# A two-expert router's dispatch with 16 bit one-hots, the choice moved into the router loop, the expert bias added in the blocks, the last sum on two engines

**Profile.** How to read it: one execution, slowest core, us unless ns; L and a number is a source line. 1 busy time by engine, 2 the same in 40 slices (tenths; PEclk the granted TensorE clock), 3 DMA queues, 4 the chain that set the end, 5 groups by cost and what they waited for, 6 DMA issues and landing times.

```text
span 1283.9 us, 16351 instructions
## 1 busy us (share of the span) xinstructions
PE 773.4 (60%) x4119; PEld 532.3 (41%) x4119; DVE 816.5 (64%) x2345; ACT 521.2 (41%) x1133; POOL 645.5 (50%) x668
## 2 busy tenths in 40 slices
PE   3558888886674100003488276776675788778770
PEld 1124344433343100003356254555332778777760
DVE  2898988897633188888323388999324644444437
ACT  3347666665466100000133047777332114444440
POOL 1899999999844000000576423444210017777770
PEclk9779999999786555555599689997887559999995
DMA  2956555644100600000510300000100001111117
GB/s 94 217 128 157 131 115 125 148 110 88 66 1 20 168 0 0 0 0 0 162 46 33 88 1 1 1 1 1 33 25 9 1 11 43 47 49 48 48 48 198
DMA packets 68044, 79.00 MB, mean 62 GB/s; under 512 B 7400, under 2 KB 42608, under 8 KB 67984
## 3 DMA queue, kind: packets, MB, share of 16 engines
q1 hardware_dynamic: 61328, 64.66, 20.6%
q0 software_dynamic: 6656, 13.64, 3.5%
HBM read 31.16 MB, written 13.57 MB: 35 GB/s over the span
## 4 chain that ended last, share of the span: by engine, by line
POOL 34%; issue 21%; DVE 18%; PE 17%; ACT 4%; DMA 4%; SPq 1%; DVEq 1%; POOLq 0%; ACTq 0%
POOL x_rows L1923 6%; POOL top_d L1933 5%; POOL decays L1824 4%; DVE hid L1621 4%; POOL arena L1824 3%; POOL arena L1815 3%; POOL R L1828 3%; POOL norm_rs L1803 3%; PE ps L919 3%; PE ps L968 2%; POOL R L1876 2%; POOL moe_d L1893 2%; DVE X L1778 1%; POOL rstd L477 1%; PE ps L815 1%
## 5 line engine op out<-in xcount | busy, mean ns | idle before, releaser
L1923 POOL DMA_INDIRECT x_rows<-y_d,hid x72 | 79.3, 1102 | 113.1 <-DVE hid L1741 91.5
L1876 POOL DMA_INDIRECT R<-tokens_d,routed_token x32 | 31.1, 972 | 208.9 <-DVE routed_token L1548 200.0
L800 PE MATMUL ps<-digits,count 128*128 128x16 f16 x56 | 10.9, 195 | 141.9 <-DVE xT L1477 141.9
L1125 ACT ACTIVATE xT<-ps,vectors 128x512 f32<-128x512 f32 x8 | 6.2, 776 | 221.0 <-PE ps L825 221.0
L1338 DVE TENSOR_TENSOR_SCAN decay_rows<-ps,decay_rows,arena 128x512 f32<-128x512 f32 x64 | 81.1, 1269 | 15.0 <-POOL arena L1815 15.0
L1040 ACT ACTIVATE xn<-R,norm_nb,norm_rs 128x128 f32<-128x128 f32 x160 | 64.8, 481 | 58.0 <-POOL norm_nb L1807 58.0
L1621 DVE RECIPROCAL hid<-hid 128x512 f32<-128x512 f32 (+3 forms) x32 | 83.1, 2619 | 7.5 <-ACT hid L1175 7.2
L1907 POOL TENSOR_TENSOR hid<-hid 128x512 f32<-128x512 f32 (+3 forms) x48 | 47.9, 998 | 77.9 <-DVE hid L1621 51.3
L1338 DVE TENSOR_TENSOR_SCAN decay_rows<-ps,arena 128x512 f32<-128x512 f32 x64 | 77.3, 1208 | 13.2 <-POOL arena L1815 13.2
L1933 POOL DMA_INDIRECT top_d<-x_rows,hid x72 | 71.6, 994 | 28.0 <-issue 20.4
L1234 ACT ACTIVATE hid<-ps,k_slots 128x128 f32<-128x128 f32 x288 | 81.9, 374 | 2.6 <-PE ps L990 2.6
(11 more groups left out here) (266 smaller groups left out, 2103.8 us busy)
## 6 DMA issues: line engine op xcount, KB each, us to landing
moe_w<-v_sb SPq DMA_DIRECT2D x128, 256.0 KB, 5.0
X<-in_L_attn_x_dram SPq DMA_DIRECT2D x4, 512.0 KB, 6.4
moe_w<-in_L_ffn_w_dram SPq DMA_DIRECT2D x8, 256.0 KB, 4.7
moe_w<-in_L_ffn_w_dram SPq DMA_DIRECT2D x1, 2048.0 KB, 9.9
tokens_d<-R SPq DMA_DIRECT2D x1, 2048.0 KB, 8.7
decay_rows<-in_L_ffn_W_dram SPq DMA_DIRECT2D x1, 2048.0 KB, 10.4
R<-moe_d SPq DMA_DIRECT2D x4, 512.0 KB, 6.1
y_d<-xn SPq DMA_DIRECT2D x8, 256.0 KB, 2.3
```

Source lines behind the costliest of these rows:

```text
L1923: nc.gpsimd.indirect_dma_start(out=block_x[:, b % 4, :], out_offset=None, in_=y_d, in_offset=bass.IndirectOffsetOnAxis(ap=token_of[:, b:b ...
```

**Old kernel.**

| what | value |
|---|---|
| time, median of 3 | 1285.87 us (1281.1 to 1288.46) |
| the profiled execution: its own time, its span | 1285.6 us, 1283.9 us |
| busy over the span | PE 773.4, DVE 816.5, ACT 521.2, POOL 645.5 us |
| the chain that ended last | POOL 34%, issue 21%, DVE 18%, PE 17%, ACT 4%, DMA 4% |
| gather of a block, `L1923 POOL DMA_INDIRECT` | x72, mean 1102 ns |
| scatter of a block, `L1933 POOL DMA_INDIRECT` | x72, mean 994 ns |
| DVE from 1000 to 1240 us | 110.39 us busy |

**Reference program.**

```python
score = jax.nn.relu(xf @ rw1 + rb1) @ rw2 + rb2              # T x 8
_, topi = jax.lax.top_k(score, 2)
mask = jnp.zeros(score.shape, bool).at[jnp.arange(T)[:, None], topi].set(True)
gate = jax.nn.softmax(jnp.where(mask, score, -jnp.inf), axis=-1)
out = jnp.zeros_like(xf)
for e in range(8):
    h = jax.nn.relu(xf @ W1[e] + b1[e])                      # 128 -> 512
    y = h @ W2[e] + b2[e]                                    # 512 -> 128
    out = out + gate[:, e:e + 1] * y
```

**Patch.** The kernel after differs in these points. VectorE chooses the experts group by group inside the router loop, one group behind the scores (`choose`), instead of for all tokens behind it. The mask, the constants for counting and the one-hots are 16 bit floats; a choice's number is split into a near part in the one-hot and a far part, with one PSUM sum for each 16 of the 64 products, put together afterwards. The one-hots lie in 16 buffers in place of 8, and their loop is unrolled. TensorE no longer makes the gated bias sums; instead VectorE copies `b2` of the block's expert with the weights and adds it as the block's result leaves PSUM. The gates are computed on VectorE after the first four blocks. In the last sum ScalarE multiplies the second expert's rows by their gates, and VectorE adds them in one instruction per group.

```diff
-        row_hot = xT[:, 0:2, :].rearrange("p u (k n) -> p (u k) n", n=P)
-        block_hot = rows512[:, 6:8, :].rearrange("p u n -> p (u n)")[:, 0:8 * BLOCKS].rearrange("p (k n) -> p k n", k=8)
+        small16 = ret[:].rearrange("p u n -> p (u n)").bitcast(F16)[:, 1024:2048]
+        iota16, before16, ones16, mask16 = [small16[:, a:b] for a, b in ((0, 128), (128, 256), (256, 384), (384, 640))]
+        row_hot = [rows512[:, u, :].bitcast(F16).rearrange("p (k n) -> p k n", k=8) for u in range(2)]
+        block_hot = [x.rearrange("p u n -> p (u n)").bitcast(F16)[:, 0:8 * BLOCKS].rearrange("p (k n) -> p k n", k=8)
+                     for x in (ret[:], v_sb[:])]
...
-            pe.wait_ge(route_ok, 1)
-            nc.tensor.matmul(ps_rank, before_in_tile, mask, start=True, stop=True)
-            nc.tensor.matmul(ps_total, all_ones, mask, start=True, stop=True).then_inc(rank_ps, 1)
-
-
-
-            pe.wait_ge(route_ok, 2)
-            for g in range(NG):
-                u = g % 2
-                pe.wait_ge(gate_T, after(g - 1))
-                for j in range(4):
-                    t = nc.tensor.transpose(ps_gT[:, P * j:P * (j + 1)], gates[:, 4 * g + j, :], ident)
-                t.then_inc(gate_t, 1)
-                for i in range(NE * g, NE * (g + 1)):
-                    pe.wait_ge(hot_ok, after(i))
-                    nc.tensor.matmul(ps_token, row_hot[:, i % 8, :], block_hot[:, i % 8, :], start=i == 0,
-                                     stop=i == 2 * NT - 1).then_inc(hot_used, 1)
-                pe.wait_ge(gate_T, after(g))
-                pe.wait_ge(gate_kept, after(g - 1))
-                for j in range(4):
-                    m = nc.tensor.matmul(ps_gb[:, P * j:P * (j + 1)], gatesT[:, u, P * j:P * (j + 1)], top_b2[:],
-                                         start=True, stop=True)
-                m.then_inc(gate_b, 1)
+            pe.wait_ge(route_ok, 3 + 2 * NG)
+            nc.tensor.matmul(ps_total, ones16, mask16, start=True, stop=True).then_inc(rank_ps, 1)
+            nc.tensor.matmul(ps_rank, before16, mask16, start=True, stop=True).then_inc(rank_ps, 1)
+
+
+
+            for i in range(2 * NT):
+                pe.wait_ge(hot_ok, after(i))
+                nc.tensor.matmul(ps_token[:, i // 16, :], row_hot[i // 8 % 2][:, i % 8, :], block_hot[i // 8 % 2][:, i % 8, :],
+                                 start=i % 16 == 0, stop=i % 16 == 15).then_inc(hot_used, 1)
...
-            act.wait_ge(shift_ok, 1)
+            act.wait_ge(shift_ok, NG)
             nc.scalar.activation(route[:, 3].rearrange("p t e -> p (t e)"), route[:, 2].rearrange("p t e -> p (t e)"),
                                  ACT.Exp).then_inc(exp_ok, 1)
-            for g in range(NG):
-                u = g % 2
-                act.wait_ge(gate_t, after(g))
-                act.wait_ge(gate_b, after(g - 2))
-                nc.scalar.activation(gatesT[:, u, :], ps_gT, ACT.Copy).then_inc(gate_T, 1)
-                act.wait_ge(gate_b, after(g))
-                nc.scalar.activation(bias_sums[:, 512 * g:512 * (g + 1)], ps_gb, ACT.Copy).then_inc(gate_kept, 1)
...
+            act.wait_ge(gates_ok, 1)
+            for g in range(NG):
+                act.wait_ge(back[g], 16 * NK + 16 * 2)
+                for t in range(4 * g, 4 * g + 4):
+                    a = nc.scalar.activation(second[:, t, :], second[:, t, :], ACT.Identity, bias=zeros[:, 0:1],
+                                             scale=top_gates[:, NT + t:NT + t + 1])
+                a.then_inc(second_weighed, 1)
...
-            def keep_logits(h, u):
-                dve.wait_ge(logit_ps, after(2 * h + u))
-                nc.vector.tensor_tensor(logits.rearrange("p (g t) e -> p g t e", t=4)[:, 2 * h + u],
-                                        ps_logit.rearrange("p (t e) -> p t e", e=NE),
...
-            with dve.Fori(0, NG // 2 - 2) as h:
-                for u in range(2):
-                    top_end(h + 1, u)
-                    top_begin(h + (1 + u), 1 - u)
-                    keep_logits(h, u)
...
+            def over(ap):
+                return ap.unsqueeze(2).to_broadcast([P, ap.shape[1], NE])
+
+            def first_of(values, top, out, key):
+
+                step(nc.vector.tensor_tensor(out, values, over(top), ALU.is_equal))
+                step(nc.vector.tensor_tensor(out, out, order.unsqueeze(1).to_broadcast([P, 4, NE]), ALU.mult))
+                step(nc.vector.tensor_reduce(key, out, AX.X, ALU.max))
+                step(nc.vector.tensor_tensor(out, out, over(key), ALU.is_equal))
+
+            def choose(g):
+
+                dve.wait_ge(logit_ps, after(g))
+                tiles = slice(4 * g, 4 * g + 4)
+                values, first, other, low = [x[:, tiles, :] for x in (logits, route[:, 0], route[:, 1], route[:, 2])]
+                second, both = [by_tile(x)[:, tiles, :] for x in (second_hot, mask)]
+                top, next_top, key = [peak[:, j, tiles] for j in (0, 1, 3)]
+                nc.vector.tensor_tensor(values, ps_logit.rearrange("p (t e) -> p t e", e=NE),
                                         rb2[:].unsqueeze(1).to_broadcast([P, 4, NE]), ALU.add).then_inc(logit_sb, 1)
...
+                dve.wait_ge(logit_sb, after(g))
+                step(nc.vector.tensor_reduce(top, values, AX.X, ALU.max))
+                nc.vector.tensor_tensor(low, values, over(top), ALU.subtract).then_inc(shift_ok, 1)
+                first_of(values, top, first, key)
+                step(nc.vector.scalar_tensor_tensor(other, first, -3e38, values, ALU.mult, ALU.add))
+                step(nc.vector.tensor_reduce(next_top, other, AX.X, ALU.max))
+                first_of(other, next_top, second, key)
+                nc.vector.tensor_tensor(both, second, first, ALU.add).then_inc(route_ok, 1)
+                nc.vector.tensor_tensor(by_tile(mask16)[:, tiles, :], second, first, ALU.add).then_inc(route_ok, 1)
+
+            for x, y in ((iota16, iota), (before16, before_in_tile), (ones16, all_ones)):
+                nc.vector.tensor_copy(x, y).then_inc(route_ok, 1)
+            top_begin(0)
+            top_begin(1)
+            top_end(0)
+            top_begin(2)
+            top_end(1)
+            for g in range(NG):
+                if g + 2 < NG:
+                    top_end(g + 2)
+                if g + 3 < NG:
+                    top_begin(g + 3)
+                if g:
+                    choose(g - 1)
+            choose(NG - 1)
...
+            dve.wait_ge(route_ok, 3)
+            for i in range(2 * NT):
+                h, k = i // 8 % 2, i % 8
+                if i >= 16:
+                    dve.wait_ge(hot_used, after(i - 16))
+                nc.vector.tensor_scalar(row_hot[h][:, k, :], iota16, slot_row[:, i:i + 1], None, ALU.is_equal)
+                nc.vector.tensor_scalar(block_hot[h][:, k, :], iota16[:, 0:BLOCKS], slot_block[:, i:i + 1],
+                                        near_id[:, i:i + 1], ALU.is_equal, ALU.mult).then_inc(hot_ok, 1)
 
             step(nc.vector.tensor_tensor(ended, block_ends.unsqueeze(1).to_broadcast([P, BLOCKS, NE]),
                                          iota[:, 0:BLOCKS].unsqueeze(2).to_broadcast([P, BLOCKS, NE]), ALU.is_le))
             step(nc.vector.tensor_reduce(expert_f, ended, AX.X, ALU.add))
             step(nc.vector.tensor_scalar(expert_of, expert_f, float(NE - 1), None, ALU.min))
-            with dve.Fori(0, 2 * NT // 8) as h:
-                for k in range(8):
-                    i = 8 * h + k
-                    dve.wait_ge(hot_used, after(i - 8))
-                    nc.vector.tensor_scalar(row_hot[:, k, :], iota, slot_row.unsqueeze(2)[:, i, :], None, ALU.is_equal)
-                    nc.vector.tensor_scalar(block_hot[:, k, :], iota[:, 0:BLOCKS], slot_block.unsqueeze(2)[:, i, :],
-                                            choice_id.unsqueeze(2)[:, i, :], ALU.is_equal, ALU.mult).then_inc(hot_ok, 1)
             dve.wait_ge(hot_used, after(2 * NT - 1))
-
-            step(nc.vector.tensor_copy(choice_f, ps_token))
-            step(nc.vector.tensor_scalar(is_empty, choice_f, 0.0, None, ALU.is_equal))
-            step(nc.vector.tensor_tensor(is_empty, is_empty, empty_id, ALU.mult))
-            step(nc.vector.tensor_tensor(choice_f, choice_f, is_empty, ALU.add))
-            step(nc.vector.tensor_scalar(choice_of, choice_f, -1.0, None, ALU.add))
+            step(nc.vector.scalar_tensor_tensor(choice_parts, ps_token, 0.0, far_id.unsqueeze(2).to_broadcast([P, 4, BLOCKS]),
+                                                ALU.is_gt, ALU.mult))
+            step(nc.vector.tensor_tensor(choice_parts, choice_parts, ps_token, ALU.add))
+            step(nc.vector.tensor_reduce(choice_f, choice_parts.rearrange("p g b -> p b g"), AX.X, ALU.add))
+            step(nc.vector.scalar_tensor_tensor(is_empty, choice_f, 0.0, empty_id, ALU.is_equal, ALU.mult))
+            step(nc.vector.scalar_tensor_tensor(choice_of, choice_f, -1.0, is_empty, ALU.add, ALU.add))
```

(82 more changed lines are left out.)

**Outcome.** New time over old: 0.958, so faster.

The kernel after takes 1231.24 us (median of 4, 1229.23 to 1235.03) against 1286.48 us before (median of 4, 1281.1 to 1288.46): a ratio of 0.958, 95% interval 0.9543 to 0.9618, 55 us less. Pages before and after: PE 773.4 and 730.2 us busy, DVE 816.5 and 828.8, ACT 521.2 and 524.4, POOL 645.5 and 643.4.

The account below looks back on a forecast made before the run. The last layer's stages follow one another, so savings count in full, with VectorE pacing the one-hots, GpSimd the blocks, loads the last sum. 24 + 8 + 8 - 3 + 6 = 43 us, from 1285.87 to about 1243 us, range 1228 to 1258.

Parts of the forecast that it names:

- Main cause: One-hot stage, 47.6 us: VectorE instead of TensorE sets the pace, 64 pairs in 21 to 27 us, about 24 us less.
- 16 bits on VectorE: One-hot stage: a pair of one-hots estimated at 0.33 to 0.42 us with 16 bits, against 0.42 us.
- Router loop: Router loop: TensorE's transposes no longer wait for VectorE's rows, about 1.2 us in each of seven groups, 8 us less.
- Ahead of the products: Last scores to first product, 20.5 us: choosing saves 3 us, counting 2 us, gates and loop entry 3 us: 8 us.
- The longer putting together: Behind the one-hot products: putting the sums together costs about 0.5 us more.
- Block loop: Block loop: GpSimd keeps the pace, VectorE has room for the bias; gates and shared memory ports may cost 3 us.
- Last sum: Last sum: VectorE's 3.2 us per group falls to near 2 us, loads then limit, 6 us of 9 won.
- The other side: Block loop: two more VectorE steps make VectorE the pace of 72 blocks, 50 us more, 1293 us; slower given 0.02.

**Why the prediction was right, and where its sizes were off.**

The prediction, 1243 us within 1228 to 1258, held the measured 1231.24 us; its sum of 43 us was 12 us short of the 55 us between the medians, and 8 us short of the 50.6 us between the two profiled spans (the profiled execution of after was the slowest of its four).

**Main cause.** Almost half of the gain lies in the stage that turns slots around with one-hot products. Before, TensorE had 47.50 us of work in 47.50 us there: 3.32 us for each eight 32 bit products, and 2.95 us for the transposes and products of the bias sums that stood between them. The change shrinks one and removes the other, and VectorE, with 64 pairs at 0.37 us, sets the pace. That the prediction named: it expected 21 to 27 us of pairs and 24 us of gain; the pairs take 23.4 us, and the products lost 24.3 us. The parts don't add up, though. With the bias work alone left out of the kernel before, the stage took 28.2 us; with 16 bit one-hots alone, 28.7 us; with both, 23.3 us without a count of 1.8 us that was moved into it. Without the bias work both engines were busy nearly throughout, TensorE for 28.09 and VectorE for 27.13 us of 28.10 us, so the last step down needed faster pairs on VectorE as well as shorter products. Whoever takes one of two loads from a full engine uncovers what stands behind it, the other load at 3.5 to 3.7 us per eight products, and taking that away too brings only 5 us more, down to VectorE's 3.0 us.

**16 bits on VectorE.** The estimate of 0.33 to 0.42 us per pair held with 0.37 us, against 0.42 us before, but only half of the difference is the 16 bits: with them alone, in the loop of before, a pair took 0.40 us. The other 0.03 us came with the rest of the change to that loop, which is unrolled with twice the buffers; which of these it was has not been tried apart. The Trainium skill, "VectorE: DVE Perf Modes", in the section "The perf-mode tier table (the rule you actually need)", gives `tensor_scalar` from SBUF 2x for fp32 and 4x for bf16, at 2048 elements; for 128 + 72 elements of 16 bits, at the clock of 0.96 GHz that the page's "Specifications" state, that is an estimate of 0.05 us less per pair. The run with 16 bits alone shows 0.02 to 0.03 us, and the measurement decides; whether the loop hid a part of the gain there has not been tried.

**Router loop: the mechanism was right, the size was not.** The prediction took away 1.2 us of waiting in each of seven groups, 8 us; measured were 12.1 us. With only the addition of the newest scores put back ahead of the next rows, in the kernel after, the loop went back from 68.4 to 80.4 us, which is the whole gain. The step that failed was to price a wait of TensorE at its length. With the addition put back TensorE waited 1.3 us in each of five groups. The one group that ran at a granted clock of 1.00 (2.4 GHz) came 1.5 us later than in the kernel after; the other four came 2.2 to 3.0 us later, at granted clocks of 0.83, 0.68, 0.98 and 0.70 in four stretches of 10 us, a mix of 2.4 and 1.2 GHz, where the kernel after had 1.00 through these groups. Hidden products, those of the router's first layer, took 5.22 us instead of 3.70 us in some groups, partial scores 1.91 us instead of 1.04 us. In the kernel before, the transposes waited in five groups and not in seven, for 1.3 to 2.0 us and not 1.2, 8 us in all: that the forecast's 8 us meet this sum is luck. The same five groups lost another 6 us in slower products, at granted clocks of 0.81 to 0.84, and for that the prediction had no term. The end of the loop gave 2 us back: from the last hidden products to the last scores it took 12.1 us after, at a granted clock of 0.79, and 10.1 us before, at 0.99.

**Ahead of the products.** 8 us were forecast for choosing one group instead of eight, counting in 16 bits, fewer gate instructions and no loop entry; measured were 9.2 us, of which 1.8 us are the count of ended blocks that only changed place, so 7.4 us. The traces bear out the parts: the choice behind the last scores took 3.1 us in place of 6.1 us (3.0 us won, 3 forecast), counting 0.5 us in place of 2.2 us (1.7 us, 2 forecast), and the rest without the moved count 2.7 us less (3 forecast). The longer putting together behind the products, charged at 0.5 us, cost 0.9 us.

**Block loop: 3 us were charged, none were paid.** The loop took 201.8 us before and 200.6 us after. VectorE's busy time between the first and last blocks rose from 83.2 to 96.2 us of 198 us, and GpSimd's gathers and scatters (1079 and 991 ns after, 1102 and 994 ns before) stayed the pace. The gates made GpSimd wait once, 1.2 us at 1030 us. With the bias in the blocks but the newest scores put back it took 200.0 us, and in two kernels without it 199.2 and 200.3 us, so the difference is within the spread among these kernels.

**Last sum.** 6 us were forecast, 7.4 us measured, but the limit was named wrong: VectorE sets the pace with 2.02 us per group after (3.19 us before), and waits for loads only ahead of the first groups. The loads come close, since ScalarE starts on a group every 1.81 us with a load as the release. Most of the gain is not ScalarE's help: with the bias addition gone and VectorE still weighing both experts, a group took 2.47 us and the stage 26.9 us. So 4.4 us of 7.4 came from the bias addition, and 3.0 us from ScalarE. Both are less than eight times the group's saving (5.8 and 3.6 us), since the first groups then wait for their loads: in both faster versions a load of about 5 us stands in the chain there, 3.2 us before.

**The other side** was that VectorE becomes the pace of the 72 blocks. It was priced at two more steps of 0.7 us together for each block, 50 us in all, and did not happen. One step was free: adding the bias as the result leaves PSUM took 291 ns where the plain copy in its place had taken 292 ns. The other, the copy of the bias, took 0.22 us per block, 15.7 us for all 72, and fit into VectorE's idle time.

**What to carry to other kernels.**

- An engine that is busy for the whole of a stage is one sum of all that it does there, and removing either of two halves can bring nearly as much as removing both. Work out which engine comes next, and at what pace, before adding gains up.
- An instruction that waits for another engine's newest result should not stand ahead of work that the other engine needs next. Handling that result one round late took a loop of 10 us per round to 7.2 us, with more work in it than before.
- A wait of TensorE inside a loop costs its length and may cost clock: read the granted clock of the loop beside the wait, and price the loop's products at both levels.

**What the runs showed of the hardware.**

- The granted clock was 0.50 (1.2 GHz) through the whole one-hot stage of the kernel before, although TensorE was busy for 47.50 of 47.50 us in it, with loads of weights in 43.10 us. Ahead of it TensorE had run nothing but the counting products, 2.1 us, in the 20 us since the last scores. A busy engine in the profile is no sign of the full clock.
- At that same clock, eight 32 bit products of 128x128 by 128x72 took 3.32 us and, with 16 bit one-hots alone put into the kernel before (granted clock 0.50 there too), eight of 16 bits back to back 0.49 us, 0.06 us each. 0.25 us each had been expected, from the 0.24 us that the trace gives a product that stands alone. In the run of eight each still lasts about 0.25 us, but they start 0.06 us apart: the pace is read from a run of products, not from the duration of one.
